# Queries as rows, scaled by the key sums on VectorE and turned by TensorE, in an attention and expert kernel

### Which function is being tuned?

```python
h = tok(x)                                     # 5 frames, relu, batch norm: (32, 121, 128)
z = layernorm(h)
q, k, v = relu(z @ Wq.T + bq), relu(z @ Wk.T + bk), z @ Wv.T + bv      # split into 8 heads of 16
k_sum = k.sum(axis=-1, keepdims=True)          # per head and position
attn = softmax(einsum('bhnd,bhmd->bhnm', q, k) / (k_sum + EPS), axis=-1)
h = h + (attn @ v) @ Wo.T + bo
z = layernorm(h)
top_v, top_i = top_k(softmax(z @ gate_w.T), 4)  # of 16 experts
top_v = softmax(top_v)
routed = sum(top_v * mlp_expert(z))            # 128 -> 512 -> gelu -> 128
shared = sum(mlp_shared(z)) / 2
return h + routed + shared
```

### Which lines change?

- ScalarE's two query activations from the projection's PSUM go. Queries and values come from one matmul with the sequence as the stationary side and `wqv` (256 columns) moving, so queries stand as rows (position on the partition).
- VectorE adds the bias (`bq_all`, spread over the partitions once), and takes the maximum with 0 times `krec` in one operation (`q_row`). TensorE turns `q_row`, and ScalarE copies it out of PSUM twice with the parity mask as its scale.
- The exponential has no scale any more, and its bias is the row maximum as it is: the two products of maxima and `krec` on VectorE go.
- All three engines get a new order of the stages in a slot; scores come two slots later than before in the numbering, and the pipeline is one slot deeper. One more group's ranks are made in the loop (`RANK_B` 12 to 11).
- The exponentials of the gate softmax on ScalarE stand behind the gelus of chunk 4 rather than of chunk 2 of the shared experts.

```diff
-    RANK_B = GATE_AT + GS - 6
+    RANK_B = GATE_AT + 3 - 6
@@ TensorE, in slot(i)
-                if lives(i - 4):
-                    nc.tensor.matmul(ps[:, MA, 0:S], wk, xlnt[:, b % 2, :], start=True, stop=True)
-                    nc.tensor.matmul(ps[:, MA, S:2 * S], wq, xlnt[:, b % 2, :], start=True, stop=True).then_inc(k_psum, 1)
-                if lives(i - 4):
-                    nc.tensor.matmul(ps[0:S, MD, V_AT:V_AT + C], xlnt[:, b % 2, :], wv, start=True, stop=True).then_inc(v_psum, 1)
+                if lives(i - 5):
+                    nc.tensor.matmul(ps[:, MA, 0:S], wk, xlnt[:, b % 2, :], start=True, stop=True).then_inc(k_psum, 1)
...
+                if lives(i - 6):
+                    b = i - 6
+                    pe.wait_ge(q_scaled, b + 1)
+                    pt1_free(i, "y", y=i - 12, b=i - 7, n=i - 8, t=i - 6)
+                    nc.tensor.transpose(ps[:, PT1, 0:S], q_row[:, b % 2, :], ident_s).then_inc(q_t_psum, 1)
...
+                if lives(i - 5):
+                    nc.tensor.matmul(ps[0:S, MD, 0:2 * C], xlnt[:, b % 2, :], wqv, start=True, stop=True).then_inc(qv_psum, 1)
@@ the scores, before at i - 5
+                if lives(i - 7):
                     b = i - 7
                     pe.wait_ge(k_sb, b + 1)
+                    pe.wait_ge(q_t_sb, b + 1)
@@ ScalarE
-                    act.wait_ge(s_top[half], b + 1)
+                    act.wait_ge(s_max[half], b + 1)
...
-                                                 bias=top_s[:, b % 4, h:h + 1], scale=krec[:, b % 4, h:h + 1])
+                                                 bias=top_s[:, b % 4, h:h + 1])
...
-                    nc.scalar.activation(k_t[:, b % 4, :], ps[:, MA, 0:S], ACT.Relu, bias=column("bk"))
-                    for g in range(G):
-                        cp = nc.scalar.activation(q_t[:, b % 4, g, :], ps[:, MA, S:2 * S], ACT.Relu, bias=column("bq", g),
-                                                  scale=column("parity", g))
-                    cp.then_inc(k_sb, 1)
+                    nc.scalar.activation(k_t[:, b % 4, :], ps[:, MA, 0:S], ACT.Relu, bias=column("bk")).then_inc(k_sb, 1)
...
+                if lives(i - 6):
+                    b = i - 6
+                    act.wait_ge(q_t_psum, b + 1)
+                    after(act, s_psum, b - 3)
+                    for g in range(G):
+                        cp = nc.scalar.activation(q_t[:, b % 4, g, :], ps[:, PT1, 0:S], ACT.Copy, scale=column("parity", g))
+                    cp.then_inc(q_t_sb, 1)
...
-                if c == 2:
+                if c == 4:
                     gates()
@@ VectorE
-                    v.tensor_tensor(top_s[:, b % 4, of], top_s[:, b % 4, of], krec[:, b % 4, of],
-                                    ALU.mult).then_inc(s_top[half], 1)
...
+                    v.tensor_tensor(q_sb[:, b % 2, :], ps[0:S, MD, 0:C], bq_all[:, :], ALU.add).then_inc(q_added, 1)
...
+                    dve.wait_ge(ks_rec, b + 1)
+                    dve.wait_ge(q_added, b + 1)
+                    after(dve, q_t_psum, b - 1)
+                    v.scalar_tensor_tensor(q_row[:, b % 2, :].rearrange("s (h d) -> s h d", d=DH),
+                                           q_sb[:, b % 2, :].rearrange("s (h d) -> s h d", d=DH), 0.0,
+                                           krec[:, b % 4, :].unsqueeze(2).broadcast_to([S, H, DH]), ALU.max, ALU.mult).then_inc(q_scaled, 1)
```

More of the change, by code:

```diff
@@ L122, in build @@
         top_s = sb("top_s", [S, 4, H])
+        q_sb = sb("q_sb", [S, 2, C])
+        q_row = sb("q_row", [S, 2, C])
         q_t = sb("q_t", [P, 4, G, S])
@@ L248, in build @@
         ks_rec = sem("ks_rec")
+        q_added = sem("q_added")
+        q_scaled = sem("q_scaled")
+        q_t_psum = sem("q_t_psum")
+        q_t_sb = sem("q_t_sb")
         v_sb = sem("v_sb")
@@ L537, in _ @@
             pe.wait_ge(bo_sb, 1)
-            nc.tensor.matmul(ps[0:S, MD, 0:C], ones, bo_v[:, :], start=True, stop=True).then_inc(bo_psum, 1)
-            pe.wait_ge(bo_sb, 2)
+            nc.tensor.matmul(ps[0:S, MD, 0:C], ones, bo_v[:, :], start=True, stop=True)
+            nc.tensor.matmul(ps[0:S, MD, C:2 * C], ones, bq, start=True, stop=True).then_inc(bo_psum, 1)
+            pe.wait_ge(bo_sb, 3)
             def ranks(g):
@@ L564, in md_free, with pt0_free, pt1_free @@
                             after(pe, s, n)
[L566 to L569 removed]
+            def pt0_free(i, last, o, w, a):
+                for s, name, n in ((o_t_sb, "o", o), (o_kept, "w", w), (p_t_sb[0], "a", a)):
+                    if name in last or not 10 <= i < B+6:
                         after(pe, s, n)
[L572 to L575 removed]
+            def pt1_free(i, last, b, y, t, n):
+                for s, name, n in ((p_t_sb[1], "b", b), (x2t_sb, "y", y), (q_t_sb, "t", t), (o_sb, "n", n)):
+                    if name in last or not 14 <= i < B+5:
                         after(pe, s, n)
@@ L610, in slot @@
             def slot(i):
-                if lives(i - 4):
[L613 to L616, removed]
+                if lives(i - 8):
+                    b = i - 8
+                    pe.wait_ge(s_exp[1], b + 1)
+                    pt1_free(i, "n", n=i - 8, t=i - 6, y=i - 13, b=i - 8)
+                    for n in range(4):
+                        mm = nc.tensor.transpose(ps[0:S, PT1, n * S:(n + 1) * S], prob[:, b % 2, 1, n, :], ident_s)
+                    mm.then_inc(p_t_psum[1], 1)
@@ L617, in slot @@
+                if i == B + 7:
+                    up(0, 3)
+                    up(0, 4)
                 if lives(i - 7):
                     b = i - 7
[L619 to L656, removed]
@@ L702, in slot @@
                     mm.then_inc(s_psum, 1)
+                if lives(i - 9):
+                    b = i - 9
+                    pe.wait_ge(o_sb, b + 1)
+                    pt0_free(i, "a", a=i - 7, w=i - 8, o=i - 9)
+                    nc.tensor.transpose(ps[:, PT0, 0:S], onorm[:, b % 2, :, :].rearrange("s h d -> s (h d)"),
+                                        ident_s).then_inc(o_t_psum, 1)
+                if i == B + 8:
+                    up(0, 6)
+                if i == B + 9:
+                    down(0, 1)
@@ new lines, in slot @@
+                if i == B + 10:
+                    down(0, 2)
+                if i == B + 11:
+                    down(0, 3)
+                if i == B + 12:
+                    up(1, 0)
+                    up(1, 1)
+                    pe.wait_ge(ranked, IN_LOOP + 1)
+                if lives(i - 13):
+                    b = i - 13
+                    pe.wait_ge(x2_sb, b + 1)
+                    pt1_free(i, "b", b=i - 7, n=i - 8, t=i - 6, y=i - 13)
+                    nc.tensor.transpose(ps[:, PT1, 0:S], x2_rows[:, b, 0:C], ident_s).then_inc(x2t_psum, 1)
@@ new lines, in slot @@
+                if lives(i - 5):
+                    b = i - 5
+                    pe.wait_ge(x_t_sb, b + 1)
+                    ma_free(i, "x", x=i - 4, k=i - 5)
+                    nc.tensor.matmul(ps[:, MA, 0:S], wk, xlnt[:, b % 2, :], start=True, stop=True).then_inc(k_psum, 1)
+                if lives(i - 9):
+                    b = i - 9
+                    pe.wait_ge(o_t_sb, b + 1)
+                    md_free(i, "s", s=i - 5, q=i - 5, v=i - 5, l=i - 13, p=i - 9, r=i - 9)
+                    if b >= RANK_B and (b - RANK_B) % GS == 0:
+                        ranks((b - RANK_B) // GS)
+                    nc.tensor.matmul(ps[0:S, MD, PR_AT:PR_AT + C], o_t[:, b % 2, :], wo, start=True, stop=True).then_inc(pr_psum, 1)
@@ new lines, in slot @@
+                if i == B + 8:
+                    up(0, 7)
+                if lives(i - 8):
+                    b = i - 8
+                    pe.wait_ge(p_t_sb[0], b + 1)
+                    pe.wait_ge(v_sb, b + 1)
+                    pt0_free(i, "o", o=i - 8, a=i - 7, w=i - 8)
+                    for n in range(4):
+                        mm = nc.tensor.matmul(ps[HP * n:HP * n + HP, PT0, 0 * S:1 * S],
+                                              v_pad[:, b % 4, 0 + n, :], prob_t[:, b % 2, 0, n, :],
+                                              start=True, stop=True)
@@ new lines, in slot @@
+                if lives(i - 8):
+                    b = i - 8
+                    pe.wait_ge(p_t_sb[1], b + 1)
+                    pt0_free(i, "o", o=i - 8, a=i - 7, w=i - 8)
+                    for n in range(4):
+                        mm = nc.tensor.matmul(ps[HP * n:HP * n + HP, PT0, 1 * S:2 * S],
+                                              v_pad[:, b % 4, 4 + n, :], prob_t[:, b % 2, 1, n, :],
+                                              start=True, stop=True)
+                    mm.then_inc(pv_psum, 1)
@@ new lines, in slot @@
+                if lives(i - 13):
+                    b = i - 13
+                    pe.wait_ge(x2t_sb, b + 1)
+                    md_free(i, "pr", p=i - 8, r=i - 8, s=i - 5, q=i - 5, v=i - 5, l=i - 13)
```

(171 more changed lines are left out.)

144 lines of the change are left out of this document (38 added, 106 removed).

### What does the profiler show before the change?

How to read it: one execution, slowest core, us unless ns; L and a number is a source line. 1 busy time by engine, 2 the same in 40 slices (tenths; PEclk the granted TensorE clock), 3 DMA queues, 4 the chain that set the end, 5 groups by cost and what they waited for, 6 DMA issues and landing times.

```text
span 697.0 us, 17965 instructions
## 1 busy us (share of the span) xinstructions
PE 619.7 (89%) x4936; PEld 505.5 (73%) x4937; DVE 331.5 (48%) x1195; ACT 414.1 (59%) x1242; POOL 337.7 (48%) x404
## 2 busy tenths in 40 slices
PE   4769989999987898599989999999999999999497
PEld 1446677777774765376689998999999999899232
DVE  1536768888885337510024444444444444444143
ACT  2749999999995443434425555555555555555254
POOL 1069600347777678773014444444444444444354
PEclk9659999999999899699999999999999999999699
DMA  8990000001111112211102222222222222211697
GB/s 171 330 261 3 3 1 3 19 25 50 49 48 47 41 42 70 76 47 42 46 12 59 69 64 62 64 60 64 61 64 61 64 62 62 62 51 35 150 242 190
DMA packets 53721, 51.10 MB, mean 73 GB/s; under 512 B 11136, under 2 KB 43233, under 8 KB 53617
## 3 DMA queue, kind: packets, MB, share of 16 engines
q1 hardware_dynamic: 42874, 33.20, 19.3%
q0 software_dynamic: 10496, 16.95, 8.3%
q10 hardware_dynamic: 279, 0.07, 0.1%
HBM read 31.28 MB, written 21.00 MB: 75 GB/s over the span
## 4 chain that ended last, share of the span: by engine, by line
PE 64%; ACT 19%; issue 6%; DMA 4%; DVE 4%; SPq 2%; POOL 0%; ACTq 0%; DVEq 0%
PE ps L787 21%; PE ps L776 17%; ACT w_flat L871 9%; PE ps L591 8%; PE ps L604 7%; DMA w_all<-results 3%; PE ps L767 2%; ACT q_t L903 2%; SPq L425 2%; ACT w_flat L879 2%; PE ps L515 1%; DMA w_flat<-xT 1%; ACT o_t L910 1%; ACT xt_all L926 1%; ACT hg_t L901 1%
## 5 line engine op out<-in xcount | busy, mean ns | idle before, releaser
L953 ACT ACTIVATE hg_t<-ps,w_flat 128x128 f32<-128x128 f32 x544 | 155.0, 368 | 142.7 <-PE ps L776 139.3
L495 POOL DMA_INDIRECT results<-pad_v,xg x136 | 135.0, 992 | 189.8 <-DVE pad_v L1297 187.1
L787 PE MATMUL ps<-w_all,hg_t 128*128 x1088 | 154.3, 285 | 9.1 <-issue 5.8
L470 POOL DMA_INDIRECT ordered<-store,slot_u x128 | 134.3, 1049 | 37.7 <-issue 34.6
L787 PEld LDWEIGHTS ps<-w_all,hg_t 128*128 128x128 f32 x1088 | 131.8, 191 | 24.9 <-issue 22.5
L776 PE MATMUL ps<-w_flat 128*128 128x128 f32 x1088 | 144.3, 276 | 0.8 <-DVE w_flat L1290 0.8
L776 PEld LDWEIGHTS ps<-w_flat 128*128 128x128 f32 x1088 | 132.1, 192 | 1.4 <-DVE w_flat L1290 1.0
L871 ACT ACTIVATE w_flat<-ps,top_s,krec 121x121 f32<-121x121 f32 x256 | 95.8, 485 | 0.3 <-DVE top_s L1127 0.3
L1279 DVE COPY w_flat<-w_all 128x516 f32 x136 | 59.8, 439 | 72.6 <-issue 72.6
L1297 DVE COPY pad_v<-ps 128x128 f32<-128x128 f32 x136 | 39.7, 292 | 93.0 <-PE ps L787 92.6
L591 PE MATMUL ps<-xt_all,w_sb 128*128 128x484 f32 x128 | 59.8, 613 | 12.3 <-ACT act_t L861 12.3
(11 more groups left out here) (175 smaller groups left out, 814.8 us busy)
## 6 DMA issues: line engine op xcount, KB each, us to landing
xg<-ordered SPq DMA_DIRECT2D x136, 64.5 KB
w_all<-results SPq DMA_DIRECT2D x8, 896.0 KB
w_all<-re_w SPq DMA_DIRECT2D x4, 1024.0 KB, 8.5
w_all<-re_w SPq DMA_DIRECT2D x16, 256.0 KB, 7.3
results<-pad_v,xg POOLq DMA_INDIRECT x136
ordered<-store,slot_u POOLq DMA_INDIRECT x128, 2.5
y<-y_all SPq DMA_DIRECT2D x8, 224.0 KB
w_flat<-xT SPq DMA_DIRECT2D x6, 187.5 KB
```

What stands on the lines that cost most here:

```text
L470: pool.indirect_dma_start(ordered, bass.IndirectOffsetOnAxis(ap=slot_u[:, k, b:b + 1], axis=0), x2_rows[:, b, :], None).then_inc(sorted_in ...
L495: pool.indirect_dma_start(results, bass.IndirectOffsetOnAxis(ap=xg_ids[:, t % U, C:C + 1], axis=0), yg[:, t % R, :], None).then_inc(yg_out ...
L787: mm = nc.tensor.matmul(ps[:, 4 + r % 2, 0:C], hg_t[:, r % 4, fb, :], w_all[:, e, at:at + C], start=(fb == 0), stop=(fb == FB - 1))
L953: g = nc.scalar.activation(hg_t[:, q % 4, fb, :], ps[:, 2 + q % 2, fb * TS:(fb + 1) * TS], ACT.Gelu, bias=w_t[:, q % 4, F + fb:F + fb + 1])
```

### How long did it take before?

| | |
|---|---|
| time, median of 3 runs | 701.88 us (699.74 to 702.63) |
| profiled execution | 699.13 us, its span 697.0 us |
| busy over the span: TensorE, ScalarE, VectorE, GpSimd | 619.7, 414.1, 331.5, 337.7 us |
| chain that ended last | PE 64%, ACT 19%, issue 6%, DMA 4%, DVE 4% |

### What did the forecast say?

ScalarE was taken to limit the attention loop, and the gate exponentials to hold TensorE behind it. Loop -10.5 us, fill and drain +2, gates -5.7 summed to -14, so 688 us, range 679 to 698.

### Faster or slower?

Run time stayed within half a per cent, down by 0.41%.

The changed kernel takes 697.9 us (median; 696.81 to 700.06) where the kernel before took 700.99 us in the same measurement. The ratio is 0.9959, 95% interval 0.9945 to 0.9974: a gain of 0.4%, clear of noise, where 2% was forecast.

The account below looks back on a forecast made before the run.

Parts of the forecast that it names:

- step 4: Attention loop's fill and drain: the longer way from keys to queries was to cost some 2 us.
- step 3: Loop slots that carry work for a group of four sequences: the forecast's sum had no term for this work.
- Step 1: Attention loop: ScalarE, busy 9.87 of 10 us, is the limit and gets back 0.5 to 0.8 us per sequence.
- Step 2: Attention loop: 4.95 us per sequence, 0.37 less, with three engines between 4.5 and 5 us; -10.5 us over 28 full slots.
- Step 5: Shared experts behind the loop: gate exponentials moved to chunk 4 shorten TensorE's 10.91 us standstill, saving 5.7 us.
- The strongest other way: Loop: VectorE's chain becomes waits between three in-order engines, slot 5.7 us (+11), fill and drain +2: 709 us; chance of slower 0.06.

### Why was the prediction right about the gates and wrong about the loop?

The forecast was 688 us (679 to 698) from 701.88; the measured median is 697.9 us against 700.99, ratio 0.9959. That the time came as near as this is luck: in the traces the way from the first to the last scores took 10.9 us more where the loop was forecast to take 10.5 us less, and some of that came back where a cost had been forecast (step 4).

**The main cause.** The change took load off the engine that limited the attention loop, ScalarE, and put the queries on a longer way through three engines. The time from one sequence's scores to the next, a slot, was forecast to fall from 5.32 to 4.95 us; it rose to 5.71 on average (22.85 for four sequences). About half of the miss lies in the plain slots (5.34 us), the other half in the two of every four that carry work for a group of four sequences (5.74 and 6.4 us).

A plain slot is no longer limited by one engine's load (by their records TensorE stands idle about 0.4 us of it and ScalarE 0.6) but by a ring of hand-offs: TensorE turns the scaled queries, ScalarE copies them out twice, the outputs' turn into the same PSUM bank waits for these copies, VectorE normalises, the probabilities' turn waits for that, and the next scores follow. With one of the two copies (0.25 us) left out, a plain slot fell from 5.34 to 5.10 us and the ratio to the kernel before from 0.9959 to 0.9918, though ScalarE was busy only 8.44 of 10 us. With the turn in another bank the plain slot was 5.13 us and the ratio 0.9915. Taking 0.2 us of matmul out of TensorE's list in that kernel moved nothing (5.12 us).

The long slot does not hang on this ring: it stayed at 6.38 us with the turn in the other bank and with one copy left out. In part it hangs on VectorE's group work (step 3).

**Step 1, ScalarE limits the loop and is relieved: right.** Exponentials went from 485 to 372 ns without their scale, and ScalarE's busy time fell from 414.1 to 397.7 us, 0.5 us per sequence, the low end of the 0.5 to 0.8 that were forecast. The Trainium skill ("ScalarE: Activation LUTs", section "What ACT_TABLE_LOAD costs") has each operand that points to one value per partition add about 93 ns to an activation. The 113 ns of this trace are near that.

**Step 2, a slot of 4.95 us: wrong, and this is the step that failed.** The forecast added up each engine's work, found 4.5 to 5 us for all three, and took the upper end of that as the slot. Measured were 5.71 us on average and 5.34 in the plain ones. The loads were read about rightly: in the window at 140 us TensorE's 8.72 of 10 us are 5.0 us per sequence, ScalarE's 8.44 are 4.8 and VectorE's 7.81 are 4.5 (the forecast's 4.6 for VectorE should have been 4.5 by its own terms). The 4.95 us left nothing for waits, though TensorE alone was at 9.33 of 10 us, or 4.96 per sequence, before the added turn. What was missed is that at nearly equal loads the time is set by the order in which the engines hand on to each other. The bank belonged in the reading: the new turn shares it with three other users, and this kernel has each of them wait for the reader before it. The Trainium skill ("PSUM — Partial Sum Buffer", section "PSUM bank collisions raise a hardware error") asks for a guard by bank and group of partitions, or more simply by bank, and not by address. No run here shows a collision, but the waits that the kernel's guard makes are what the turn in the other bank took away.

**Step 3, the group work of four sequences: left out of the sum, and it counted.** Four sequences took 0.49 us more than four plain slots before and 1.49 us more after, so two thirds of the loop's slowdown against the kernel before (1.56 us per four sequences) lie here and not in the plain slots. On the chain of the 6.4 us slot stand the ranks, their addition and the joining of the statistics of four sequences on VectorE. With four of the six joining operations left out, in the kernel with the turn in the other bank, the long slot fell from 6.38 to 5.99 us. What makes the rest of its excess, and the slot of 5.74 us, stays open.

**Step 4, fill and drain cost 2 us: wrong in sign.** The fill cost 2.9 us. From the last scores to the last logits (the gate's matmuls) the new loop needs 27.5 us instead of 35.0, and 0.3 us come back before the next chunk of the shared experts: in sum 4.9 us less. In this stretch the stages behind the scores stand six slots deep instead of seven, and by its records TensorE is idle 2.9 us instead of 5.7. Its granted clock was 0.83 from 220 to 240 us before, with waits of up to 1.4 us ahead of matmuls, and 1.00 after. How much of the 7.5 us each of these makes was not tried.

**Step 5, moving the gate exponentials gives 5.7 us: right in time, in part by luck.** TensorE's wait fell from 10.91 to 5.52 us, and the stretch from the down projections of chunk 1 to the end of chunk 7 from 103.57 to 97.82 us. As forecast, the new wait ends with the sums that VectorE adds behind the exponentials. But it was priced at 5.24 us by what passed before between the first gate exponential and TensorE's restart, and now only 3.51 us pass there; the other 2.0 us lie ahead of the exponential, in the last gelus and a table load of 1.28 us. The old kernel with nothing but this move took 692.74 us, ratio 0.9904 (0.9877 to 0.993). The whole gain of the change is this line, and if the parts add up, the loop gives about 0.55% of it back.

**The strongest other way** was named as a loop of waits between three in-order engines with a slot of 5.7 us. The mean slot came out at that, but not for the reason given alone: the named chain ran over key sums, scaled queries, turn and maxima, while the plain slot's ring runs over the copies, the outputs' turn and the normalising, and the mean takes in the group work. Its time, 709 us, was too high by 11 us, 6.9 of them because fill and drain were a gain of 4.9 us and not a cost of 2.

### What carries over to other kernels?

When the engine that limits a loop is relieved and the others lie within a tenth of it, don't take the next highest load as the new period: walk one iteration along the hand-offs, with every shared bank as a hand-off of its own, and add that ring up. Do it once more for the iterations that carry extra work. A new stage on an engine with time to spare can still cost its full length if it lies on the ring: one 0.25 us copy made 0.24 us of the plain slot here. And in a change of several parts, price each by itself: here the smallest, one line, was worth more than the whole.

### What was not expected?

A chain that shows one engine end to end is not proof that the engine is full. In the kernel with the turn in the other bank, the chain of a plain slot was all TensorE, 5.12 us; with 0.2 us of its matmul taken out the slot was still 5.12 us, and the piece behind had grown from 0.29 to 0.48 us.

TensorE's wait of 5.52 us at the gates was followed by a lower granted clock (0.68 over 300 to 310 us), as the one of 10.91 us had been (0.50 over 280 to 290 us): 64 records of down projection took 10.04 us instead of 7.13, and before, eight records took 6.51 us, as long as sixteen elsewhere. Halving the wait did not do away with that part of its price, about 3 us either way.
